# A recurrent decoder kernel: three kinds of matmul cut into halves of TensorE's columns, with a new order of the work

### What does this kernel compute?

```python
x = layernorm(x + attn(x))        # linear attention with exp features, then relu(h @ W1 + b1) @ W2 + b2
x = layernorm(x + xattn(x, ctx))  # retention: scores = (q @ k.T) * decay_mask; scores @ v
x = layernorm(x + ffn(x))         # a recurrence over the first axis of x:
def step(c, xt):                  # xt: one 64 x 128 sequence; 128 steps, one after the other
    ft = sigmoid(xt @ wf.T + c @ uf.T + bf)
    it = sigmoid(xt @ wi.T + c @ ui.T + bi)
    gt = tanh(xt @ wc.T + c @ uc.T + bc)
    return ft * c + it * gt
# h = tanh(x @ wo.T + c_final @ uo.T + bo)
```

### What was edited?

- `gate_matmul`, `second_layer0/1`, `attention_scores0/1` and `retention_scores` issue each product as two matmuls, one with the first 64 columns of the stationary operand that writes partitions 0 to 63, one with the last 64 that writes partitions 64 to 127.
- For the two kinds of scores each half also takes only its own sequence's 64 moving columns, so the blocks across sequences are not computed any more. The scores lie in half as many columns of PSUM; VectorE's masking reads them twice over by a broadcast and writes tiles of the same size as before.
- The order of stages is new on all engines. On TensorE the halved kinds stand in three groups for each block: step 0, the second layer, the retention scores and step 1; the attention scores and step 2; step 3.
- PSUM banks are dealt out anew, the loads' order too, tile 1 is projected ahead of tile 0, some semaphores are new or gone, and the written-out beginning and end follow the new order.

```diff
+        def both(of, n):
+            return of.rearrange("p (j n) -> p j n", j=n).unsqueeze(2).broadcast_to([P, n, 2, SEQ])
+
+        def masked(table, n):
+            return c(table).rearrange("p (s n) -> p s n", s=2).unsqueeze(1).broadcast_to([P, n, 2, SEQ])
...
-        Z, FEAT_T = [bank[4], bank[2]], [bank[5], bank[2]]
-        VQ = [bank[7], bank[5]]
-        NORM_T, HID, Y, X1_T = bank[6], [bank[2], bank[2]], bank[3], bank[3]
-        Q, K, V, RSC, ROUT, X2_T = bank[7], bank[7], bank[6], bank[7], bank[4], bank[3]
-        ASC, NUM = bank[5], [bank[5], bank[6]]
+        Z, FEAT_T = [bank[3], bank[4]], [bank[3], bank[2]]
+        VQ = [bank[7], bank[2]]
+        NORM_T, HID, Y, X1_T = bank[6], [bank[6], bank[3]], bank[5], bank[7]
+        Q, K, V, RSC, ROUT, X2_T = bank[5], bank[7], bank[3], bank[7], bank[4], bank[7]
+        ASC, NUM = bank[3], [bank[5], bank[6]]
...
             def gate_matmul(g, k):
 
-                return pe.matmul(gate(g, k), gate_u[:, g, :], state[:], start=False, stop=True, skip_group_check=True)
+                for half in HALVES:
+                    mm = pe.matmul(gate(g, k)[half, :], gate_u[:, g, half], state[:], start=False, stop=True,
+                                   skip_group_check=True)
+                return mm
...
             def second_layer1(b):
                 pe.wait_ge(relu23_a, b + 1)
                 for f in (2, 3):
                     for t in range(T):
-                        mm = pe.matmul(Y[:, t * P:(t + 1) * P], hidden[:, f, t * P:(t + 1) * P], w("w2")[:, f * P:(f + 1) * P],
-                                       start=(f == 0 and t == 0), stop=(f == FC - 1), skip_group_check=True)
+                        for half in HALVES:
+                            mm = pe.matmul(Y[half, t * P:(t + 1) * P], hidden[:, f, t * P:(t + 1) * P][:, half],
+                                           w("w2")[:, f * P:(f + 1) * P], start=(f == 0 and t == 0), stop=(f == FC - 1),
+                                           skip_group_check=True)
...
             def retention_scores(b):
+                pe.wait_ge(kT_p, b + 1)
                 pe.wait_ge(qT_p, b + 1)
                 for t in range(T):
                     r = slice(t * P, (t + 1) * P)
-                    mm = pe.matmul(RSC[:, r], kT[:, r], qT[:, r], start=True, stop=True)
+                    for half in HALVES:
+                        mm = pe.matmul(RSC[half, t * SEQ:(t + 1) * SEQ], kT[:, r][:, half], qT[:, r][:, half],
+                                       start=True, stop=True)
...
             def attention_scores1(b):
                 for h in range(HEADS):
-                    at = (1 * HEADS + h) * P
-                    mm = pe.matmul(ASC[:, at:at + P], featT[:, 1, (HEADS + h) * P:(HEADS + h + 1) * P],
-                                   featT[:, 1, h * P:(h + 1) * P], start=True, stop=True)
+                    at = (1 * HEADS + h) * SEQ
+                    for half in HALVES:
+                        mm = pe.matmul(ASC[half, at:at + SEQ], featT[:, 1, (HEADS + h) * P:(HEADS + h + 1) * P][:, half],
+                                       featT[:, 1, h * P:(h + 1) * P][:, half], start=True, stop=True)
...
             def body(i):    # TensorE; a wait on a semaphore between stages is left out here
+                second_layer0(i - 3)
+                second_layer1(i - 3)
+                retention_scores(i - 4)
                 step1_cand(i - 5)
                 step1_gates(i - 5)
+                turn_u(i - 2)
                 turn_features1(i - 1)
+                turn_features0(i - 1)
                 retention_output(i - 4)
                 keys(i - 3)
+                first_layer0(i - 2)
                 attention_scores0(i - 1)
                 attention_scores1(i - 1)
-                retained_values(i - 3)
-                first_layer0(i - 2)
                 step2_cand(i - 5)
                 step2_gates(i - 5)
+                project_vqk1(i)
+                turn_x1(i - 3)
                 attend0(i - 1)
                 attend1(i - 1)
-                turn_x1(i - 3)
-                project_vqk0(i)
-                first_layer1(i - 2)
-                project_z0(i)
-                turn_x2(i - 4)
+                retained_values(i - 3)
                 step3_cand(i - 5)
                 step3_gates(i - 5)
-                project_vqk1(i)
-                project_z1(i)
+                turn_x2(i - 4)
+                project_z1(i)
+                first_layer1(i - 2)
                 queries(i - 3)
-                second_layer0(i - 2)
+                project_vqk0(i)
                 gates_of_x_lo(i - 4)
+                project_z0(i)
                 gates_of_x(i - 4)
                 step0_cand(i - 4)
                 step0_gates(i - 4)
-                second_layer1(i - 2)
-                turn_features0(i)
-                retention_scores(i - 3)
-                turn_u(i - 1)
...
             def mask_scores(b):
                 dve.wait_ge(asc1_mm, b + 1)
-                dve.tensor_tensor(attn_w[:].rearrange("p t (h n) -> p (t h) n", h=HEADS),
-                                  ASC[:].rearrange("p (j n) -> p j n", j=T * HEADS),
-                                  c("causal").unsqueeze(1).broadcast_to([P, T * HEADS, P]), ALU.mult).then_inc(aw_v, 1)
+                dve.tensor_tensor(attn_w[:].rearrange("p t (h s n) -> p (t h) s n", h=HEADS, s=2),
+                                  both(ASC[:, 0:T * HEADS * SEQ], T * HEADS), masked("causal", T * HEADS), ALU.mult).then_inc(aw_v, 1)
```

More of the change, by code:

```diff
@@ L515, in state_sum, with second_layer0, second_layer1, retention_scores @@
                 pe.matmul(bank[2][:, 0:D], state2[:].rearrange("p a b -> p (a b)"), out_u[:], start=False, stop=True).then_inc(f_add_mm, 1)
+            def second_layer0(b):
+                pe.wait_ge(relu01_a, b + 1)
+                for f in (0, 1):
+                    for t in range(T):
+                        for half in HALVES:
+                            mm = pe.matmul(Y[half, t * P:(t + 1) * P], hidden[:, f, t * P:(t + 1) * P][:, half],
+                                           w("w2")[:, f * P:(f + 1) * P], start=(f == 0 and t == 0), stop=(f == FC - 1),
+                                           skip_group_check=True)
+            def second_layer1(b):
+                pe.wait_ge(relu23_a, b + 1)
+                for f in (2, 3):
+                    for t in range(T):
+                        for half in HALVES:
+                            mm = pe.matmul(Y[half, t * P:(t + 1) * P], hidden[:, f, t * P:(t + 1) * P][:, half],
+                                           w("w2")[:, f * P:(f + 1) * P], start=(f == 0 and t == 0), stop=(f == FC - 1),
+                                           skip_group_check=True)
+                mm.then_inc(y1_mm, 1)
+            def retention_scores(b):
+                pe.wait_ge(kT_p, b + 1)
+                pe.wait_ge(qT_p, b + 1)
+                for t in range(T):
+                    r = slice(t * P, (t + 1) * P)
+                    for half in HALVES:
+                        mm = pe.matmul(RSC[half, t * SEQ:(t + 1) * SEQ], kT[:, r][:, half], qT[:, r][:, half],
+                                       start=True, stop=True)
+                mm.then_inc(rsc_mm, 1)
             def step1_cand(b):
@@ L532, in turn_features1, with turn_features0 @@
                 mm.then_inc(feat_T1, 1)
+            def turn_features0(b):
+                pe.wait_ge(exp0k_a, b + 1)
+                for j in range(4):
+                    mm = pe.transpose(FEAT_T[0][:, j * P:(j + 1) * P], feat[:, 0, j * M:(j + 1) * M], ident)
+                mm.then_inc(feat_T0, 1)
             def retention_output(b):
-                pe.wait_ge(rv_a, b + 1)
                 pe.wait_ge(rw_v, b + 1)
@@ L577, in first_layer0, with attention_scores0, attention_scores1 @@
                 mm.then_inc(hid0_mm, 1)
+            def attention_scores0(b):
+                pe.wait_ge(featT0_a, b + 1)
+                for h in range(HEADS):
+                    at = (0 * HEADS + h) * SEQ
+                    for half in HALVES:
+                        mm = pe.matmul(ASC[half, at:at + SEQ], featT[:, 0, (HEADS + h) * P:(HEADS + h + 1) * P][:, half],
+                                       featT[:, 0, h * P:(h + 1) * P][:, half], start=True, stop=True)
+            def attention_scores1(b):
+                pe.wait_ge(featT1_a, b + 1)
+                for h in range(HEADS):
+                    at = (1 * HEADS + h) * SEQ
+                    for half in HALVES:
+                        mm = pe.matmul(ASC[half, at:at + SEQ], featT[:, 1, (HEADS + h) * P:(HEADS + h + 1) * P][:, half],
+                                       featT[:, 1, h * P:(h + 1) * P][:, half], start=True, stop=True)
+                mm.then_inc(asc1_mm, 1)
             def step2_cand(b):
@@ L602, in attend1, with retained_values, step3_cand, step3_gates @@
                 mm.then_inc(num1_mm, 1)
[L604 to L609, removed]
```

(461 more changed lines are left out.)

1760 lines of the change are left out of this document (765 added, 995 removed).

### What did one profiled run look like?

One profiled execution on the slowest core, in us unless ns is written; L12 is line 12 of the kernel. 1 busy time (PEld: TensorE's weight loads), 2 busy tenths in 40 slices (PEclk: granted clock), 3 DMA queues, 4 the chain that ended last, 5 costly groups with the idle time before them and its releaser, 6 DMA issues.

```text
span 555.1 us, 13895 instructions
## 1 busy us (share of the span) xinstructions
PE 534.9 (96%) x4126; PEld 500.0 (90%) x4126; DVE 462.7 (83%) x1851; ACT 441.4 (80%) x1392; POOL 323.5 (58%) x586
## 2 busy tenths in 40 slices
PE   8999999999999999999999999999999999999990
PEld 6788999999999999999999999999999999988880
DVE  3589888988888888888898888888888798863697
ACT  4587888888888888888888888888778887763497
POOL 1145666656666665566665666666546664772286
PEclk9999999999999999999999999999999999999996
DMA  5111111011111111111101110110100110100034
GB/s 189 48 39 48 31 40 36 19 35 38 38 38 38 38 38 38 38 31 36 36 16 32 38 38 28 47 38 28 48 26 24 31 58 1 28 13 2 11 127 166
DMA packets 21635, 23.48 MB, mean 42 GB/s; under 512 B 2401, under 2 KB 19426, under 8 KB 21474
## 3 DMA queue, kind: packets, MB, share of 16 engines
q1 hardware_dynamic: 21602, 23.08, 13.3%
HBM read 18.88 MB, written 4.19 MB: 42 GB/s over the span
## 4 chain that ended last, share of the span: by engine, by line
PE 84%; DVE 6%; ACT 3%; DMA 2%; issue 1%; POOL 1%; SPq 0%; POOLq 0%; DVEq 0%
PE gate_banks L409 13%; PE bank L403 8%; PE bank L404 7%; PE bank L405 7%; PE bank L701 5%; PE bank L667 5%; PE gate_banks L684 4%; PE bank L719 3%; PE banks L593 3%; PE banks L711 3%; PE banks L560 3%; PE bank L531 2%; PE bank L539 2%; PE banks L567 2%; PE banks L552 2%; PE banks L600 2%
## 5 line engine op out<-in xcount | busy, mean ns | idle before, releaser
L409 PE MATMUL gate_banks<-state,gate_u 128*128 128x64 f32 x768 | 101.3, 267 | 0.3 <-DVE state L2136 0.3
L409 PEld LDWEIGHTS gate_banks<-state,gate_u 128*128 128x128 f32 x768 | 96.7, 191 | 3.8 <-DVE state L2084 1.9
L1977 DVE TENSOR_SCALAR x<-bank,mv,rstd 128x128 f32<-128x128 f32 x128 | 44.1, 402 | 2.3 <-POOL rstd L2922 1.6
L2934 POOL TENSOR_TENSOR x_lo<-x1T,x_hi 128x256 fp32r<-128x256 f32 x32 | 23.6, 739 | 36.0 <-ACT x1T L1369 33.2
L403 PE MATMUL bank<-sw_hi,x_lo 128*128 128x512 f32 x96 | 41.6, 434 | 0.0
L2946 POOL TENSOR_TENSOR x_lo<-x2T_all,x_hi 128x256 fp32r<-128x256 f32 x32 | 23.6, 738 | 28.3 <-ACT x_hi L1399 24.1
L403 PE MATMUL bank<-n_hi,sw_lo 128*128 128x256 f32 x128 | 39.1, 305 | 0.0
L404 PE MATMUL bank<-sw_lo,x_hi 128*128 128x512 f32 x96 | 38.1, 397 | 0.0
L405 PE MATMUL bank<-sw_hi,x_hi 128*128 128x512 f32 x96 | 38.0, 396 | 0.0
L405 PE MATMUL bank<-n_hi,sw_hi 128*128 128x256 f32 x128 | 35.8, 280 | 0.0
L404 PE MATMUL bank<-n_lo,sw_hi 128*128 128x256 f32 x128 | 35.7, 279 | 0.0
(11 more groups left out here) (228 smaller groups left out, 1981.5 us busy)
## 6 DMA issues: line engine op xcount, KB each, us to landing
xT<-x_cols SPq DMA_DIRECT2D x32, 128.0 KB, 2.1
x_attn<-x_rows SPq DMA_DIRECT2D x32, 128.0 KB, 2.0
x_mlp<-x_rows SPq DMA_DIRECT2D x32, 128.0 KB, 2.1
ctxT<-ctx_cols SPq DMA_DIRECT2D x32, 128.0 KB, 2.1
out<-x_all SPq DMA_DIRECT2D x14, 256.0 KB, 2.0
wts<-weights SPq DMA_DIRECT2D x1, 1285.0 KB, 7.2
out<-x_all SPq DMA_DIRECT2D x4, 128.0 KB, 1.7
con<-consts SPq DMA_DIRECT2D x1, 320.0 KB, 4.5
```

The lines of the kernel that those rows point to most:

```text
L409: return pe.matmul(gate(g, k), gate_u[:, g, :], state[:], start=False, stop=True, skip_group_check=True)
L1977: ins = dve.tensor_scalar(dst[:, t, :], src[t] if isinstance(src, list) else src[:, t, :], mv[n][:, t, 0:1], rstd[n][:, t:t + 1], ALU.subt ...
L2934: pool.tensor_tensor(x1_lo[:], x1T[:], x1_hi[:].bitcast(F32), ALU.subtract).then_inc(x1lo_p, 1)
```

### How long did it take before?

| what | value |
|---|---|
| median of three runs | 557.58 us (557.41 to 557.71) |
| profiled execution, its time | 556.94 us |
| its span in the profile | 555.1 us |
| TensorE matmul (PE) busy | 534.9 us (96%), 4126 records |
| TensorE weight loads (PEld) busy | 500.0 us (90%) |
| VectorE (DVE) busy | 462.7 us (83%) |
| ScalarE (ACT) busy | 441.4 us (80%) |
| GpSimd (POOL) busy | 323.5 us (58%) |
| PE's share of the chain that ended last | 84% |
| granted TensorE clock, mean | 0.991 |

### Faster or slower?

Change in run time: -5.0%.

The changed kernel took 529.68 us, the median of four runs (528.81 to 530.81), against 557.55 us before on the same chip: a ratio of 0.950, with a 95% interval of 0.948 to 0.952. The span of its profiled execution is 529.0 us, against 555.1 us.

The account below looks back on a forecast made before the run. TensorE was taken to bound the whole loop; halved steps and scores (3.8 to 1.9 us) less 1.0 us of turns net -0.9 us a block, -29 us over 32 blocks, giving 529 us, range 506 to 560.

Parts of the forecast that it names:

- TensorE bounds the loop, so that its saving per block is the kernel's: Whole loop: TensorE busy 319.9 of 320 us; each microsecond less of it shortens the 15.02 us block equally, until VectorE's limit.
- Steps and scores cost half: Recurrence steps, attention and retention scores in each block: halves run beside each other, so 3.8 us become 1.9.
- The second layer stays: Second layer in each block: it streams the same columns in both halves, so its cost (0.95 us per half layer) stays.
- Six turns a block, 0.17 us each: TensorE changing between whole and half matmuls: if it must run empty, 0.17 us a turn, six cost 1.0 us a block.
- The sum: Net over the loop: -0.9 us a block, 32 blocks, -29 us.
- The way to end slower, loads that queue behind each other: Halves' loads queue, steps and scores cost as before, turns add 1.0 us a block: 590 us; chance of slower 0.22.
- The order: New order of stages: it may cost or give a few us at the kernel's ends.
- VectorE's 13.2 us a block: VectorE's busy time in each block, 0.88 x 15.02 us: the limit to which savings on TensorE shorten the block.

### Why was the prediction right?

The main cause of the gain of 27.9 us: two matmuls on different halves of TensorE's columns load and multiply beside each other, which takes 1.8 us off each block of an engine that was full. The turns, the changes of TensorE between whole and halved matmuls, give 0.9 us of it back. With both matmuls of a gate product put on the same half (and so on the same partitions of PSUM), a step of the recurrence cost 0.69 us in place of 0.35 and the kernel took 567.07 us in one run; with all products whole in the new order it took 556.66 us, as before.

Point by point:

- **TensorE bounds the loop, so that its saving per block is the kernel's.** Right. It was busy 319.9 of 320 us before and 299.9 of 300 us after; the block went from 15.02 to 14.07 us.
- **Steps and scores cost half.** Forecast as 3.8 us to 1.9, the turns counted apart. Between halved neighbours a step costs 0.35 us in place of 0.62 (four of them -1.08), the attention scores 0.46 in place of 0.89 (-0.43), the retention scores 0.23 in place of 0.45 (-0.22): 1.73 us less where 1.9 were forecast. The forecast halved the time of a step outright; the measured ratio is 0.57. Inside a whole step five of the six distances between starts are 0.11 us and the first is 0.06, on average 0.62 / 6 = 0.103 us; a pair of half passes takes 0.058 us, and a half pass alone, with its partner on the same columns, also takes 0.058 us. So the 0.11 us of a pass were close to halved, and the one short distance of the whole step is what the forecast missed. Whole passes that stream 128 columns cost 0.11 us too (0.89 us for eight), though a step streams only 64: what they stream does not set the time, and their loads of 128 columns, twice those of a half pass, are the explanation left.
- **The second layer stays.** Nearly: 0.95 + 0.89 us became 0.88 + 0.87, 0.09 us less. It streams 128 columns in both forms, so the overlap seems only to make up for the doubled number of passes; no run puts its two matmuls on one half. Its halves are worth something else: whole again between halved neighbours, it cost two more turns and the kernel took 542.77 us. It is halved so that TensorE need not turn.
- **Six turns a block, 0.17 us each.** Right, a little high. All six show as 0.15 us on the first piece behind a turn: steps of 0.50 us in place of 0.35, scores of 0.38 in place of 0.23, whole pieces of 0.37, 0.43 and 0.37 in place of 0.23, 0.28 and 0.22. Together 0.9 us, where 1.0 was forecast. The forecast took the price for the time that a pass lasts beyond its distance to the next, 0.17 us; its size came out close, but no run tests what TensorE does in that time. The Trainium skill's page "TensorEngine Tiling (Array Packing)", Key Properties, says that changing the mode drains TensorE and that different tiles can load and multiply in parallel; these rows fit both, with 0.15 us for a turn and 0.35 us for a step on two halves where one half takes 0.69.
- **The sum.** 1.73 + 0.09 - 0.90 = 0.92 us a block by the pieces, 0.95 by the period, 0.9 by the forecast. Over 32 blocks the forecast made 29 us of it; 27.9 came. The small misses, too much saved by the steps, nothing by the second layer and too much paid for the turns, cancel, so that 529 us forecast and 529.68 measured lie so close is in part luck. From the first block's step 0 to the last's the span shrank from 452.0 us (58.3 to 510.3) to 426.5 (56.7 to 483.2), 0.82 us a block on average. The last blocks, where each step waits for the one before through ScalarE and VectorE and TensorE is kept busy with matmuls whose results nobody uses, gain less: the last of them took 10.3 us before and 10.0 after. What comes ahead of the first step took 1.6 us less and what follows the last step 0 took 1.1 us more.
- **The way to end slower, loads that queue behind each other.** It did not happen: with such loads a step would have stayed at 0.62 us, and it is at 0.35. But the forecast left a nearer danger unnamed, an order with more turns: the same halves in the order of before, with 14 turns a block, made the kernel 1.6% slower than before, 566.49 us (ratio 1.016, 1.009 to 1.022).
- **The order.** It brought nothing alone (ratio 0.999, 0.996 to 1.002) and all the difference with the halves: 566.49 us in the old order (with its banks and ends), 529.68 in the new. Neither part of the change is a gain without the other.

### What carries over to other kernels?

Where TensorE is full with float32 products whose passes stream fewer columns than they load (64 against 128 here), or whose useful blocks are 64x64 on the diagonal, two matmuls on different halves of the columns take close to half the time; one that streams 128 columns and uses them all gained almost nothing here (1.84 to 1.75 us). Count the turns first: each cost 0.15 us here, so a halved piece must save more than that for every turn it brings. Put the halved pieces beside each other, and halve even a neutral piece that would stand between them.

### What was not expected of the hardware?

VectorE's 13.2 us a block (281.39 / 320 x 15.02) were taken as the next bound. They are no fixed floor: in the changed kernel the same instructions, 52 a block, fill 271.70 / 300 x 14.07 = 12.7 us, while the costly groups last as long as before one by one (the masking of the attention scores 667 ns in both kernels, though it reads half as many different scores). With the order alone it was back at 266.08 / 300 x 15.00 = 13.3 us, and with the second layer whole it was 266.83 / 300 x 14.48 = 12.9 us. The traces show where most of it went: busy time counts a stretch once where the spans of two instructions overlap. Over 15 blocks of the middle, from 150 us on, VectorE's spans add up to 16.0 us a block before and 15.8 after, and cover 13.3 and 12.8 us by this count; of the 0.5 us that the busy time fell, 0.4 is more overlap of neighbouring spans and 0.1 shorter spans. How tightly VectorE is filled does not decide it alone: it was busy 0.89 of the middle both with the order alone (13.3 us) and with the second layer whole (12.9 us).
